# Reciprocal deviations of an FFN: transposed to rows and spread by transfers, in place of broadcast transposes

### What does this kernel compute?

```python
xn = _layernorm(x)                               # x: (8, 1024, 256)
x = x + _L0_attn_ref(xn, ...) + _L0_ffn_ref(xn, ...)

# FFN, three blocks
h = x
for blk in range(3):
    i0, i1 = (2 * blk, 2 * blk + 1)
    y = _qlora_linear(h, qweights[i0], scales[i0], biases[i0], lora_a[i0], lora_b[i0])
    y = _layernorm(y, ln_gamma[blk], ln_beta[blk])      # over the 256 features
    y = jax.nn.gelu(y, approximate=False)
    y = _qlora_linear(y, qweights[i1], scales[i1], biases[i1], lora_a[i1], lora_b[i1])
    h = y + h
```

### Which lines change?

TensorE makes one transpose of `rsf` (128 x 4) into the first four rows of a bank, ScalarE copies 4 x 128 to `rs_rows`, and SyncE issues four transfers, each of which reads one row of 128 from one partition and writes it to all 128 partitions of `rb`. SyncE's own order is: the loads of the batch, then the six groups of four transfers, then the stores (the head has its first two groups ahead of its loads of `RES`). The orders of the other engines are as they were.

```diff
+        rs_rows = sb("rs_rows", [HT, 2, P])
...
+            def spread_rows(i, h, j):
+
+                sp.wait_ge(rows_ready[h], nth(i, NBLK, j))
+                for t in range(HT):
+                    sp.dma_start(rb[:, h, t * P:(t + 1) * P],
+                                 rs_rows[t:t + 1, h, :].unsqueeze(1).broadcast_to([1, P, P])).then_inc(rb_ready[h], 16)
...
                 next_x(i, 0)
                 next_x(i, 1)
+                spread_rows(i, 0, 0)
+                spread_rows(i, 1, 0)
+                spread_rows(i, 0, 1)
+                spread_rows(i, 1, 1)
+                spread_rows(i, 0, 2)
+                spread_rows(i, 1, 2)
                 store(i, 0)
                 store(i, 1)
...
-            def rb_copy(i, h, j, at):
+            def rows_copy(i, h, j, at):
+
                 r, n = rotating(i, ("rs", h, j), at)
                 act.wait_ge(rot_full[r], n + 1)
-                act.activation(rb[:, h, :], RB[r][:], ACT.Copy).then_inc(rb_ready[h], 1)
+                act.activation(rs_rows[:, h, :], RB[r][0:HT, 0:P], ACT.Copy).then_inc(rows_ready[h], 1)
...
-                dve.wait_ge(rb_ready[h], nth(i, NBLK, j))
+                dve.wait_ge(rb_ready[h], 16 * HT * nth(i, NBLK, j))
...
-                    "rs": lambda h, j: (rb_ready[h], nth(i, NBLK, j)),
+                    "rs": lambda h, j: (rows_ready[h], nth(i, NBLK, j)),
...
-            def spread_rstd(i, h, j, at):
+            def turn_rstd(i, h, j, at):
 
                 r = take(i, ("rs", h, j), at)
                 pe.wait_ge(frstd_ready[h], nth(i, NBLK, j))
-                for t in range(HT):
-                    ins = pe.transpose(RB[r][:, t * P:(t + 1) * P], rsf[:, h, t:t + 1].broadcast_to([P, P]), ident[:])
-                ins.then_inc(rot_full[r], 1)
+                pe.transpose(RB[r][0:HT, 0:P], rsf[:, h, :], ident[:]).then_inc(rot_full[r], 1)
```

More of the change, by code:

```diff
@@ L232, in block_kernel @@
         ffn_full = [[sem(f"ffn_full{h}{m}") for m in range(NC)] for h in range(2)]
-        sq_ready, sqs_ready, fsum_ready, fvar_ready, frstd_ready, rb_ready, yn_ready, g_ready, h_ready = (
+        sq_ready, sqs_ready, fsum_ready, fvar_ready, frstd_ready, rows_ready, rb_ready, yn_ready, g_ready, h_ready = (
             [sem(f"{n}{h}") for h in range(2)]
-            for n in ("sq_ready", "sqs_ready", "fsum_ready", "fvar_ready", "frstd_ready", "rb_ready", "yn_ready", "g_ready",
-                      "h_ready"))
+            for n in ("sq_ready", "sqs_ready", "fsum_ready", "fvar_ready", "frstd_ready", "rows_ready", "rb_ready",
+                      "yn_ready", "g_ready", "h_ready"))
         e_ready, k_ready, ks_ready, ss_ready, sse_ready, guess_ready, guess_sq_ready, \
@@ L341, in head @@
                 load_row(gamma_r, gamma.unsqueeze(0))
+                spread_rows(0, 0, 0)
+                spread_rows(0, 1, 0)
                 load_res(0, 0, HEAD)
@@ L345, in head @@
                 next_x(0, 1)
+                spread_rows(0, 0, 1)
+                spread_rows(0, 1, 1)
+                spread_rows(0, 0, 2)
+                spread_rows(0, 1, 2)
                 store(0, 0)
@@ L735, in head @@
                 k_exp(0, 1, HEAD)
-                rb_copy(0, 0, 0, HEAD)
+                rows_copy(0, 0, 0, HEAD)
                 k_square(0, 1)
                 k_exp(0, 2, HEAD)
-                rb_copy(0, 1, 0, HEAD)
+                rows_copy(0, 1, 0, HEAD)
                 gelu(0, 0, 0, 0)
@@ L760, in head @@
                 square(0, 1, 1, 1, HEAD)
-                rb_copy(0, 0, 1, HEAD)
+                rows_copy(0, 0, 1, HEAD)
                 gelu(0, 0, 1, 0)
                 g_copy(0)
-                rb_copy(0, 1, 1, HEAD)
+                rows_copy(0, 1, 1, HEAD)
                 gelu(0, 0, 1, 1)
@@ L777, in head @@
                 xt_copy(1, 0, 1, HEAD)
-                rb_copy(0, 0, 2, HEAD)
+                rows_copy(0, 0, 2, HEAD)
                 square(0, 1, 2, 0, HEAD)
@@ L783, in head @@
                 g_higher(0, 0, 2, 1)
-                rb_copy(0, 1, 2, HEAD)
+                rows_copy(0, 1, 2, HEAD)
                 ln1_normalise(1, 1, HEAD)
@@ L798, in body @@
                 square(i, 1, 0, 0, BODY)
-                rb_copy(i, 0, 0, BODY)
+                rows_copy(i, 0, 0, BODY)
                 square(i, 1, 0, 1, BODY)
@@ L805, in body @@
                 gelu(i, 0, 0, 1)
-                rb_copy(i, 1, 0, BODY)
+                rows_copy(i, 1, 0, BODY)
                 g_higher(i, 0, 0, 1)
@@ L821, in body @@
                 q_exp(i, 1, 0, BODY)
-                rb_copy(i, 0, 1, BODY)
+                rows_copy(i, 0, 1, BODY)
                 gelu(i, 0, 1, 0)
@@ L826, in body @@
                 g_higher(i, 0, 1, 1)
-                rb_copy(i, 1, 1, BODY)
+                rows_copy(i, 1, 1, BODY)
                 gelu(i, 1, 1, 0)
@@ L839, in body @@
                 square(i, 1, 2, 0, BODY)
-                rb_copy(i, 0, 2, BODY)
+                rows_copy(i, 0, 2, BODY)
                 square(i, 1, 2, 1, BODY)
@@ L845, in body @@
                 g_higher(i, 0, 2, 1)
-                rb_copy(i, 1, 2, BODY)
+                rows_copy(i, 1, 2, BODY)
                 gelu(i, 1, 2, 0)
@@ L863, in tail @@
                 k_exp(i, 2, TAIL)
-                rb_copy(i, 0, 0, TAIL)
+                rows_copy(i, 0, 0, TAIL)
                 k_square(i, 2)
@@ L869, in tail @@
                 gelu(i, 0, 0, 1)
-                rb_copy(i, 1, 0, TAIL)
+                rows_copy(i, 1, 0, TAIL)
                 g_higher(i, 0, 0, 1)
@@ L883, in tail @@
                 q_exp(i, 1, 0, TAIL)
-                rb_copy(i, 0, 1, TAIL)
+                rows_copy(i, 0, 1, TAIL)
                 gelu(i, 0, 1, 0)
@@ L887, in tail @@
                 gelu(i, 0, 1, 1)
-                rb_copy(i, 1, 1, TAIL)
+                rows_copy(i, 1, 1, TAIL)
                 g_higher(i, 0, 1, 1)
@@ L900, in tail @@
                 square(i, 1, 2, 1, TAIL)
-                rb_copy(i, 0, 2, TAIL)
+                rows_copy(i, 0, 2, TAIL)
                 gelu(i, 0, 2, 0)
-                rb_copy(i, 1, 2, TAIL)
+                rows_copy(i, 1, 2, TAIL)
                 gelu(i, 0, 2, 1)
@@ L1827, in head @@
                 project_k(0, 1, HEAD)
-                spread_rstd(0, 0, 0, HEAD)
+                turn_rstd(0, 0, 0, HEAD)
                 project_k(0, 2, HEAD)
-                spread_rstd(0, 1, 0, HEAD)
+                turn_rstd(0, 1, 0, HEAD)
                 weight_transpose(4)
@@ L1851, in head @@
                 add_g(0, 4, HEAD)
-                spread_rstd(0, 0, 1, HEAD)
+                turn_rstd(0, 0, 1, HEAD)
                 turn_squares(0, 1, 1, HEAD)
@@ L1856, in head @@
                 add_g(0, 7, HEAD)
-                spread_rstd(0, 1, 1, HEAD)
+                turn_rstd(0, 1, 1, HEAD)
                 shift_sums()
@@ L1872, in head @@
                 first_high(0, 1, 2, HEAD)
-                spread_rstd(0, 0, 2, HEAD)
+                turn_rstd(0, 0, 2, HEAD)
                 first_low(0, 1, 2)
@@ L1879, in head @@
                 rows_state(0, 1)
-                spread_rstd(0, 1, 2, HEAD)
+                turn_rstd(0, 1, 2, HEAD)
                 rows_high(0, 0, HEAD)
@@ L1901, in body @@
                 first_low(i, 1, 0)
-                spread_rstd(i, 0, 0, BODY)
+                turn_rstd(i, 0, 0, BODY)
                 project_k(i, 2, BODY)
@@ L1906, in body @@
                 project_q(i, 0, 1, BODY)
-                spread_rstd(i, 1, 0, BODY)
+                turn_rstd(i, 1, 0, BODY)
                 second_high(i, 0, 0, BODY)
@@ L1924, in body @@
                 add_g(i, 5, BODY)
-                spread_rstd(i, 0, 1, BODY)
+                turn_rstd(i, 0, 1, BODY)
                 add_g(i, 6, BODY)
@@ L1930, in body @@
                 make_vk(i, BODY)
-                spread_rstd(i, 1, 1, BODY)
+                turn_rstd(i, 1, 1, BODY)
                 second_high(i, 0, 1, BODY)
@@ L1943, in body @@
                 first_low(i, 1, 2)
-                spread_rstd(i, 0, 2, BODY)
+                turn_rstd(i, 0, 2, BODY)
                 attend(i, 1, BODY)
@@ L1951, in body @@
                 rows_state(i, 1)
-                spread_rstd(i, 1, 2, BODY)
+                turn_rstd(i, 1, 2, BODY)
                 rows_high(i, 0, BODY)
@@ L1974, in tail @@
                 project_k(i, 2, TAIL)
-                spread_rstd(i, 0, 0, TAIL)
+                turn_rstd(i, 0, 0, TAIL)
                 project_k(i, 3, TAIL)
@@ L1978, in tail @@
                 project_q(i, 0, 0, TAIL)
-                spread_rstd(i, 1, 0, TAIL)
+                turn_rstd(i, 1, 0, TAIL)
                 project_q(i, 1, 0, TAIL)
@@ L1997, in tail @@
                 turn_squares(i, 1, 1, TAIL)
-                spread_rstd(i, 0, 1, TAIL)
+                turn_rstd(i, 0, 1, TAIL)
                 add_g(i, 6, TAIL)
@@ L2001, in tail @@
                 project_q(i, 1, 1, TAIL)
-                spread_rstd(i, 1, 1, TAIL)
```

(5 more changed lines are left out.)

### Where does the old version spend its time?

How to read it: one execution, slowest core, us unless ns; L and a number is a source line. 1 busy time by engine, 2 the same in 40 slices (tenths; PEclk the granted TensorE clock), 3 DMA queues, 4 the chain that set the end, 5 groups by cost and what they waited for, 6 DMA issues and landing times.

```text
span 606.9 us, 10623 instructions
## 1 busy us (share of the span) xinstructions
PE 579.0 (95%) x3429; PEld 498.7 (82%) x3429; DVE 529.8 (87%) x1204; ACT 405.0 (67%) x619; POOL 418.1 (69%) x393
## 2 busy tenths in 40 slices
PE   7999999999999999999999999999999999999995
PEld 6787889788897879878897888978799787987885
DVE  4689898898988989898997998989898898989797
ACT  3774666848767567766768487684876757786742
POOL 5776666777765876658668687568767596776774
PEclk9999999999999999999999999999999999999999
DMA  9103001400032000500004000240004100030001
GB/s 263 45 2 133 7 2 56 153 2 1 1 124 83 0 0 28 162 17 0 0 35 173 0 0 0 79 128 0 0 0 158 49 0 0 35 105 0 2 0 71
DMA packets 11461, 29.02 MB, mean 48 GB/s; under 512 B 2592, under 2 KB 4272, under 8 KB 11440
## 3 DMA queue, kind: packets, MB, share of 16 engines
q1 hardware_dynamic: 11408, 28.74, 14.0%
q10 hardware_dynamic: 32, 0.02, 0.0%
HBM read 20.37 MB, written 8.39 MB: 47 GB/s over the span
## 4 chain that ended last, share of the span: by engine, by line
PE 67%; DVE 11%; issue 7%; ACT 7%; POOL 6%; DMA 1%; ACTq 0%; POOLq 0%; DVEq 0%
PE bank L1525 18%; PE bank L1652 9%; PE bank L1531 9%; PE bank L1641 7%; PE bank L1663 5%; PE bank L1598 5%; PE bank L1617 3%; PE bank L1625 2%; PE bank L1608 2%; ACT fw L651 2%; DVE fw L944 2%; POOL gl L264 2%; ACT L651 2%; POOL hTl L269 2%; POOL sqs L426 1%
## 5 line engine op out<-in xcount | busy, mean ns | idle before, releaser
L264 POOL TENSOR_TENSOR gl<-fw,gh 128x512 fp32r<-128x512 f32 x80 | 102.9, 1301 | 41.5 <-DVE gh L958 33.5
L641 ACT ACTIVATE fw<-bank,b1c 128x512 f32<-128x512 f32 x96 | 62.1, 685 | 71.8 <-PE bank L1531 71.8
L426 POOL TENSOR_TENSOR sqs<-fw 128x512 f32<-128x512 f32 x48 | 62.4, 1299 | 64.7 <-ACT fw L641 64.2
L269 POOL TENSOR_TENSOR hTl<-hT,hTh 128x512 fp32r<-128x512 f32 x40 | 59.6, 1506 | 38.1 <-DVE hTh L962 36.8
L944 DVE SCALAR_TENSOR_TENSOR fw<-bank,b1c,rb 128x512 f32<-128x512 f32 x96 | 68.4, 747 | 15.7 <-ACT rb L647 15.4
L651 ACT ACTIVATE fw<-fw,vec 128x512 f32<-128x512 f32 x96 | 74.5, 808 | 10.9 <-DVE fw L944 10.4
L1652 PE MATMUL bank<-K,XN 128*128 128x256 f32 x256 | 61.5, 379 | 0.0
L401 POOL TENSOR_TENSOR rsf<-vef,neghalf 128x4 f32<-128x4 f32 x48 | 50.3, 1049 | 14.1 <-DVE vef L935 12.6
L1652 PEld LDWEIGHTS bank<-K,XN 128*128 128x128 f32 x256 | 46.8, 190 | 6.4 <-issue 0.2
L401 POOL TENSOR_TENSOR rs<-ve,neghalf 128x2 f32<-128x2 f32 (+1 forms) x48 | 40.0, 835 | 13.7 <-DVE ve L1052 6.4
L452 POOL TENSOR_TENSOR qTl<-eq,qTh 128x512 fp32r<-128x512 f32 x32 | 43.8, 1368 | 4.4 <-DVE qTh L1015 4.4
(11 more groups left out here) (170 smaller groups left out, 1703.7 us busy)
## 6 DMA issues: line engine op xcount, KB each, us to landing
X<-in_L_attn_x_dram SPq DMA_DIRECT2D x16, 512.0 KB, 6.3
RES<-in_L_attn_x_dram SPq DMA_DIRECT2D x16, 512.0 KB, 4.4
out_dram<-RES SPq DMA_DIRECT2D x14, 512.0 KB, 2.8
XNB<-in_L_ffn_qweights_dram SPq DMA_DIRECT2D x2, 512.0 KB, 7.0
out_dram<-RES SPq DMA_DIRECT2D x4, 256.0 KB, 2.0
RES<-in_L_ffn_qweights_dram SPq DMA_DIRECT2D x1, 512.0 KB, 8.7
Y<-in_L_ffn_lora_a_dram SPq DMA_DIRECT2D x4, 96.0 KB, 4.8
Wp<-in_L_attn_Wq_dram SPq DMA_DIRECT2D x1, 256.0 KB, 5.0
```

The lines of the kernel that those rows point to most:

```text
L264: engine.tensor_tensor(gl[:, h, m, :], fw[:, h, m, :], gh[:, h, m, :].bitcast(F32), ALU.subtract).then_inc(g_low[h][m], 1)
L269: engine.tensor_tensor(hTl[m][:, half(h)], hT[m][:, half(h)], hTh[m][:, half(h)].bitcast(F32), ALU.subtract).then_inc(h_low[h][m], 1)
L426: pool.tensor_tensor(sqs[:, h, :], fw[:, h, 0, :], fw[:, h, 1, :], ALU.add).then_inc(sqs_ready[h], 1)
L641: act.activation(fw[:, h, m, :], FB[h][m][:], ACT.Square, bias=b1c[:, m, j:j + 1]).then_inc(sq_ready[h], 1)
```

### What were the times without the change?

| | |
|---|---|
| time, median of 2 runs | 608.88 us |
| the profiled execution: span | 606.9 us |
| TensorE matmul busy | 579.0 us (95%) |
| VectorE busy | 529.8 us (87%) |
| ScalarE busy | 405.0 us (67%) |
| GpSimd busy | 418.1 us (69%) |
| granted TensorE clock | 9 tenths or more in all 40 slices |
| chain that ended last | PE 67%, DVE 11%, issue 7%, ACT 7%, POOL 6%, DMA 1% |
| DMA | 11461 packets, 29.02 MB |

### Did it help?

Change in run time: +88.6%.

| | before | after |
|---|---|---|
| time, median of 2 runs | 608.88 us | 1151.13 us |
| span of the profiled execution | 606.9 us | 1148.0 us |
| TensorE busy | 579.0 us (95%) | 669.2 us (58%) |
| VectorE busy | 529.8 us (87%) | 532.0 us (46%) |
| granted TensorE clock, tenths | 9 and over | 6 to 9 |

The ratio is 1.886 (95% interval 1.877 to 1.896): the kernel takes nearly twice the time, 542 us more. The forecast was 673 us in a range of 640 to 712 us.

A forecast was written before the change was run, and what follows sets the result against it. TensorE, busy 95% in fixed order, was taken as the bound, with the deviations mid-chain. Block delays of 11.5 us a batch less credits gave 8 us, 64 us for eight: 609 + 64 = 673 us, range 640 to 712 us.

The forecast's parts named there:

- The direction and the mechanism of the loss: Whole kernel: four transfers lengthen a chain with next to no slack at the second product; slower given 0.95.
- the 0.18 us before TensorE's second product: Second product: read as TensorE starting 0.18 us after its wait ended, so next to no slack there.
- the quickest landing of the page is 2.0 us, so rb is there about 4 us after the copy: Each spread: four issues take 1.8 us or more, then a 2.0 us landing, so rb about 4 us after the copy.
- The term of 3.5 us net: Each of 48 chains: about 4 us for transfers against 0.65 us saved on transposes and copy, net 3.5 us more.
- the two halves of a block overlap, so I count each block's delay once: FFN blocks: one delay for each block, not each half, making 11.5 us a batch.
- Its own terms of 5, 3.5 and 3 us: Delays of the first, second and third block of a batch, each counted once, 11.5 us together.
- Half 0 of the first block behind the loads of X: First FFN block: issues wait behind two X loads until about 260 us; GELU begins near 262, 5 us late.
- such held-up queues: Risk above the sum: VectorE and ScalarE queues held up in order behind a late rb; no separate size.
- The credit of 3.6 us a batch: Each batch: 1.6 us of TensorE work and about 2 us of vanishing waits taken off 11.5 us, leaving 8 us.
- What the change takes away: TensorE: three of four transposes, a quarter of a microsecond, 48 times, some 12 us; also some 0.4 us of each copy.
- The forecast's other side: Products between halves cover 3.5 us, small transfers pass the loads: 599 us; faster given 0.02, within 2% 0.03.
- The clock: Risk above the sum: TensorE gaps long enough to lower its granted clock, then 0.9 and over; no separate size.

### Why the forecast of 673 us fell short

The main cause: each of the 48 spreads (four transfers that fill `rb` for one half and block) reads 262 KB out of SBUF partitions 0 to 3, one partition for each transfer, and that source gives 26 to 27 GB/s, so `rb` comes 11.2 us after the small copy and all engines come to wait for it. With the same transfers reading all 128 partitions the kernel took 794 us in place of 1151 us; with a single transfer of long runs from one partition it took 1149 us. Bytes from one place cost, and not runs or issues. The second cause is that all 48 waits count, where the forecast counted 24, one for the two halves of a block.

**The direction and the mechanism of the loss held.** The forecast put the result in the middle of a chain with next to no slack and expected the transfers to lengthen it. One row was misread on the way: the 0.18 us before TensorE's second product is the time that TensorE sat idle until `gh` came, and not the time from the end of that wait to the start. Left without its transfers the kernel took 598.9 us against 609.2 us, so they carry the whole loss. VectorE's waits for them, 529.9 us, are nearly the whole distance of 552 us between this and 1151 us.

**The step that failed first: "the quickest landing of the page is 2.0 us, so rb is there about 4 us after the copy".** It took the landing of a store of 256 KB, which reads 128 partitions, for transfers that read one. The transfers landed 7.7 us after issue in the median, and the last came 11.2 us after the copy. With each partition read from itself the same transfers landed in 1.9 us and `rb` was there some 4 us after the copy, as forecast. The term of 3.5 us net was thus near for another source, and should have held 262 KB at 27 GB/s, 9.7 us, with issue and landing around it. With 16 neighbouring source partitions (0 to 15) the transfers stayed at or under 111 GB/s in slices of 0.25 us; with 16 spread out (0, 4, 8 to 60) they reached 209 GB/s, so the limit belongs to something that neighbours share. The Trainium skill, SBUF — State Buffer, section "Door 1: The DMA port swizzle", says that partitions 0 to 3 lie behind one of sixteen ports and gives 27.6 GB/s for them and 104 GB/s for partitions 0 to 15. The traces agree, with 26 to 27 GB/s for one source partition at a time and with 82 to 111 GB/s in the full slices of the run with sixteen neighbours.

**The step that failed second: "the two halves of a block overlap, so I count each block's delay once".** They do not. The chain of waits of the kernel after, from one spread to the next within the second block (start us, us, what):

```profile
504.00 9.43 DMA rb<-rs_rows
...
513.46 0.76 DVE fw L971
...
514.96 0.58 ACT G L704
...
515.59 2.08 PE bank L1700 x8
517.67 0.23 PE bank L1651
...
517.92 0.28 ACT rs_rows L674
...
520.01 9.42 DMA rb<-rs_rows
```

Half 1's transpose (L1651) stands in TensorE's order behind a product that needs `G`, `G` stands in ScalarE's order behind half 0's GELU, and that waits for half 0's `rb`. So half 1 cannot begin its transfers before half 0 has its own. In all three blocks ScalarE's order has half 1's small copy behind half 0's GELU, and VectorE waited at each of the 48 places, 10.6 to 11.8 us in this batch. Even with 128 source partitions, where the 4 us were right, the kernel took 794 us, 121 us over the forecast. Its own terms of 5, 3.5 and 3 us, counted for both halves, make 23 us a batch and not 11.5, which is 92 of these 121 us.

**Half 0 of the first block behind the loads of X: the order right, the delay too small.** The forecast had GELU 5 us late there. With each partition read from itself, GELU began 12.4 us after the small copy began, where in the kernel before the copy began at 252.10 us and GELU at 256.98 us, 4.9 us later. So it was 7.5 us late (start us, us; ScalarE):

```profile
418.64 0.25 ACT L674 ACTIVATE rs_rows<-bank 4x128 f32<-4x128 f32 x1
...
429.03 0.69 ACT L695 ACTIVATE E<-bank,neg 128x512 f32<-128x512 f32 x1 [8.48 <-DVE ss L1001]
...
431.03 1.52 ACT L678 ACTIVATE fw<-fw,vec 128x512 f32<-128x512 f32 x2
```

The forecast let the time between copy and GELU absorb part of the delay. It could not: a step of attention (L695) stands ahead of GELU in ScalarE's order and waited 8.48 us for VectorE, which stood at `rb`. The forecast had named such held-up queues as a risk above its sum. In the other five places of that batch GELU came 2.3 to 3.4 us late. The six make 23.0 us, and the kernel took 23.2 us more for each batch than the kernel before (794 - 609 = 185 us for eight). With one transfer from all partitions VectorE waited 7.2 us there and 1.6 to 2.7 us in the other five places, so the loads cost about 5 us of that wait. In the kernel after, VectorE's wait behind the loads (11.2 us) is no longer than the others: the slow transfers need their 10 us there as elsewhere.

**The credit of 3.6 us a batch did not come.** The forecast took 1.6 us of TensorE work off a delay of 3.5 us from which it had taken the shorter transposes and copy already, so that part was counted twice. The other 2 us were waits that were to vanish; since the six delays, measured against the kernel before, already make the whole 23 us, nothing is left to take off for them. The credit is 29 of the 121 us.

**What the change takes away: 12 us forecast, 10 us measured**, 1.7% of the time, by leaving out the transfers alone (599 us). The forecast's other side gave 599 us too, though its own 609 - 12 is 597.

**The clock: named as a risk, and present.** TensorE, idle since 505.6 us, was granted half its clock from 508 us on, and over the whole kernel 0.77 of it. The first second-product matmuls behind such a wait last 630 ns in the mean where they lasted 410 ns. TensorE's matmul busy time rose from 579 to 669 us, though three of four transposes are gone. Most of that did not add to the time: the kernel after took 552 us more than the one without transfers, VectorE waited 530 us for them, and the 22 us left over are what stays for the clock and all else together, net. With the four transfers from 128 partitions under 1 us is left over, and with the single one the waits pass the loss by 5 us, so this rest is no exact measure. The clock was not tried alone.

### What carries over to other kernels?

Before pricing a transfer between SBUF tiles, ask how many partitions its source touches: a broadcast out of one partition moved 262 KB at 27 GB/s here, 10 us, and the landing time of a store that reads all 128 says nothing about it. Then follow the fixed orders of all engines from the late result to the next use of the same step: if the next one stands behind something that needs the first, every wait counts and none overlaps. Even the best form tried, one transfer that landed in 2.3 us from all partitions, lost 114 us (725.6 against 611.7 us beside it) to four transposes and a copy of 0.6 us, since that landing stood 48 times in a chain without slack.

### What did the runs show of the hardware?

- A broadcast from one SBUF partition to 128 moves at 26 to 27 GB/s in runs of 512 B and at 27 GB/s in runs of 2 KB (four transfers of 64 KB issued in a row land after 4.4 to 10.1 us each, 7.7 us in the median; one of 256 KB after 11.1 us).
- With sixteen source partitions it matters where they lie: 0 to 15 gave 829 us and 2.5 us to landing, 0, 4, 8 to 60 gave 801 us and 2.0 us, all 128 gave 794 us and 1.9 us. In slices of 0.25 us the neighbours stayed at or under 111 GB/s, and the sixteen spread out reached 209 GB/s.
- A transfer of 64 KB between SBUF tiles with 128 source partitions lands 1.9 us after issue, one of 256 KB 2.3 us.
- VectorE's own instructions were not slowed by the transfers: its busy time is 532.0 us after and 532.5 us without them. TensorE's were, at a granted clock of 0.77 on average: the first matmuls of the second product took 630 ns against 410 ns.
